# Gated attention with a mixture of experts on eight cores: eight experts' gate and up for all 512 tokens in one pass, one tangent for the shared gate, a new order of every engine

**Profiler page.** One profiled execution on the slowest core, in us unless ns is written; L12 is line 12 of the kernel. 1 busy time (PEld: TensorE's weight loads), 2 busy tenths in 40 slices (PEclk: granted clock), 3 DMA queues, 4 the chain that ended last, 5 costly groups with the idle time before them and its releaser, 6 DMA issues.

```text
span 135.3 us, 3280 instructions; the slowest of 8 cores (133.4 to 135.3 us)
## 1 busy us (share of the span) xinstructions
PE 125.4 (93%) x1199; PEld 116.4 (86%) x1199; DVE 99.2 (73%) x290; ACT 65.3 (48%) x157; POOL 59.6 (44%) x86
## 2 busy tenths in 40 slices
PE   6997966797999898999999999999999999999991
PEld 4656854794989787999899999999999999999991
DVE  1588779989999999878996867748756546555572
ACT  0547864446992849837725652433333243243230
POOL 5315534942592588874429593000133242424400
PEclk9999999999999999999999999999999999999999
DMA  3879966668949981760491000004700400500002
GB/s 98 148 184 308 290 185 173 142 176 206 297 93 188 300 323 54 199 191 7 78 252 63 0 0 0 5 5 136 256 6 0 155 0 0 160 2 0 0 0 78
DMA packets 8772, 16.09 MB, mean 119 GB/s; under 512 B 1234, under 2 KB 4532, under 8 KB 8756
## 3 DMA queue, kind: packets, MB, share of 16 engines
q1 hardware_dynamic: 8180, 15.62, 40.7%
q10 hardware_dynamic: 576, 0.26, 1.5%
HBM read 15.32 MB, written 0.56 MB: 117 GB/s over the span
## 4 chain that ended last, share of the span: by engine, by line
PE 65%; DVE 16%; DMA 7%; SPq 5%; issue 3%; ACT 2%; DVEq 0%
PE ffn_ps L835 17%; PE ffn_ps L837 16%; PE ffn_ps L836 16%; DMA raw<-in_weights 7%; PE att_ps L835 4%; PE att_ps L836 4%; PE att_ps L837 4%; DVE w_lo L727 4%; SPq L325 2%; DVE x_norm L673 1%; SPq L337 1%; PE att_ps L875 1%; DVE row_max L632 1%; DVE ffn_ps L763 1%; DVE stats L607 1%
## 5 line engine op out<-in xcount | busy, mean ns | idle before, releaser
L835 PE MATMUL ffn_ps<-x2t_hi,w_hi 128*128 128x256 f32 x172 | 49.5, 288 | 0.7 <-DVE x2t_lo L679 0.6
L837 PE MATMUL ffn_ps<-x2t_hi,w_lo 128*128 128x256 f32 x172 | 48.4, 281 | 0.0
L836 PE MATMUL ffn_ps<-x2t_lo,w_hi 128*128 128x256 f32 x172 | 48.4, 281 | 0.0
L454 POOL TENSOR_TENSOR act<-act,spread 128x256 f32<-128x256 f32 x31 | 23.8, 768 | 43.2 <-DVE act L734 41.4
L835 PEld LDWEIGHTS ffn_ps<-x2t_hi,w_hi 128*128 128x128 f32 x172 | 32.4, 188 | 1.7 <-issue 1.5
L837 PEld LDWEIGHTS ffn_ps<-x2t_hi,w_lo 128*128 128x128 f32 x172 | 32.4, 188 | 0.0
L836 PEld LDWEIGHTS ffn_ps<-x2t_lo,w_hi 128*128 128x128 f32 x172 | 32.4, 188 | 0.0
L571 ACT ACTIVATE h_hi<-ffn_ps 128x256 fp32r<-128x256 f32 (+1 forms) x43 | 16.4, 382 | 25.2 <-DVE ffn_ps L763 24.9
L564 ACT ACTIVATE act<-ffn_ps 128x256 f32<-128x256 f32 (+1 forms) x44 | 16.7, 383 | 20.5 <-PE ffn_ps L837 19.6
L763 DVE SCALAR_TENSOR_TENSOR ffn_ps<-act,ffn_ps 128x256 f32<-128x256 f32 (+1 forms) x43 | 18.1, 424 | 8.4 <-POOL act L454 8.2
L734 DVE SCALAR_TENSOR_TENSOR act<-act,ffn_ps 128x256 f32<-128x256 f32 (+1 forms) x44 | 18.2, 415 | 8.1 <-ACT act L564 7.8
(11 more groups left out here) (114 smaller groups left out, 185.1 us busy)
## 6 DMA issues: line engine op xcount, KB each, us to landing
raw<-in_weights SPq DMA_DIRECT2D x21, 384.0 KB, 6.6
spread<-combine_rows SPq DMA_DIRECT2D x8, 512.0 KB, 5.2
v_raw<-in_values SPq DMA_DIRECT2D x4, 264.0 KB, 7.2
k_block<-in_keys SPq DMA_DIRECT2D x12, 64.0 KB, 3.5
resid<-in_x SPq DMA_DIRECT2D x4, 128.0 KB, 3.8
out<-resid SPq DMA_DIRECT2D x4, 128.0 KB, 2.8
k_block<-in_keys ACTq DMA_DIRECT2D x4, 64.0 KB, 4.3
raw<-in_last_gate_up SPq DMA_DIRECT2D x1, 128.0 KB, 4.8
```

The lines of the kernel that those rows point to most:

```text
L454: nc.gpsimd.tensor_tensor(act[:, n % ACTS, :], act[:, n % ACTS, :], spread[:, quad % RING, e % QUAD, :], ALU.mult).then_inc(weighted, 1)
L835: nc.tensor.matmul(out_ap, a_hi, b_hi, start=first, stop=False, skip_group_check=True)
L836: nc.tensor.matmul(out_ap, a_hi, b_lo, start=False, stop=False, skip_group_check=True)
L837: return nc.tensor.matmul(out_ap, a_lo, b_hi, start=False, stop=last, skip_group_check=True)
```

**Old kernel.**

- time before, median of 3: 136.56 us (136.47 to 136.71)
- time of the profiled execution: 137.07 us
- its span, slowest core: 135.3 us (cores: 133.4 to 135.3)
- PE busy: 125.4 us, 93%
- DVE busy: 99.2 us, 73%
- ACT busy: 65.3 us, 48%
- POOL busy: 59.6 us, 44%
- weights read: 21 transfers of 384 KB, and one split in two
- chain that ended last: PE 65%, DVE 16%, DMA 7%, queue of SyncE 5%

**Computes.**

```python
# x: (64, 64, 256), ctx_2048: (64, 64, 256), float32; HEADS = 16, E = 16 experts of width 128, SH_F = 704
def _mha(q, k, v):
    B, Sq, D = q.shape
    Sk = k.shape[-2]
    hd = D // HEADS
    ...
    scores = jnp.einsum('bhqd,bhkd->bhqk', qh, kh) / math.sqrt(hd)
    ...
    scores = jnp.where(causal[None, None], scores, jnp.asarray(MASKED_BIAS, scores.dtype))
    attn = jax.nn.softmax(scores, axis=-1)
    out = jnp.einsum('bhqk,bhkd->bhqd', attn, vh)
    return out.transpose(0, 2, 1, 3).reshape(B, Sq, D)

def _L0_ffn_ref(hidden_states, w_router, w_gate, w_up, w_down, w_sh_gate, w_sh_up, w_sh_down, w_sh_expert_gate):
    ...
    router_logits = x @ w_router
    probs = jax.nn.softmax(router_logits, axis=-1)
    topk_w, topk_ids = jax.lax.top_k(probs, TOP_K)          # TOP_K = 4
    topk_w = topk_w / jnp.sum(topk_w, axis=-1, keepdims=True)
    combine = jnp.sum(jax.nn.one_hot(topk_ids, E, dtype=x.dtype) * topk_w[..., None], axis=1)
    g = jnp.einsum('th,ehf->tef', x, w_gate)
    u = jnp.einsum('th,ehf->tef', x, w_up)
    act = jax.nn.silu(g) * u
    act = act * combine[:, :, None]
    moe_out = jnp.einsum('tef,efh->th', act, w_down)
    sg = jax.nn.silu(x @ w_sh_gate) * (x @ w_sh_up)
    shared = sg @ w_sh_down
    gate = jax.nn.sigmoid(x @ w_sh_expert_gate)
    out = moe_out + gate * shared
    return out.reshape(b, s, h)

x = x + jnp.tanh(g_xattn[0]) * _L0_xattn_ref(_layernorm(x, axis=-1), ctx_2048, ctx_2048)
x = x + jnp.tanh(g_ffn[0]) * _L0_ffn_ref(_layernorm(x, axis=-1), ...)
```

**Patch.**

- The units are 36 in place of 44: chunks 0 to 13 (shared, and experts 0 to 7) for the first group; chunks 0 to 5 for the second; chunks 14 to 21 (experts 8 to 15) once for both groups, with gate and up matmuls 512 columns wide, each in a bank of its own, two pairs of banks in turn; then chunks 6 to 13 for the second group, over five banks. The down matmuls keep their shape and number, and so do all other matmuls of the model.
- Tanh, gate, combine weight, up and the two parts of a joint unit work on 512 elements each. Their buffer is the one that held the attention's probabilities, with room for four; the hidden parts have two slots of 512.
- The combine weights are loaded by unit: up to four experts of 256 tokens, or two of 512.
- The sigmoid of the shared gate is 0.5 + 0.5 tanh(x/2): one tangent on ScalarE, from logits copied in one operation, where before VectorE negated, the exponential followed, and VectorE added 1 and took a reciprocal. ScalarE no longer waits for the last of the four routing steps before its exponential.
- The order of every engine is new (that of TensorE is shown), and the zero matmuls are 75 in place of 79.

```diff
-TAIL = GROUPS * CHUNKS - 1
...
-HIDDEN = 4
 ACTS = 3
-QUAD, RING = 4, 2
-QUADS = EXPERTS // QUAD
+RING = 2
+BOTH = GROUPS * GROUP
+ROW = 2 * BOTH
...
+NARROW = SHARED_CHUNKS + 8
+UNITS = [(0, s) for s in range(NARROW)] + [(1, s) for s in range(SHARED_CHUNKS)] + \
+    [(None, s) for s in range(NARROW, CHUNKS)] + [(1, s) for s in range(SHARED_CHUNKS, NARROW)]
+TAIL = len(UNITS) - 1
+JOINT = NARROW + SHARED_CHUNKS
+LAST_NARROW = JOINT + CHUNKS - NARROW
+FIRST_OF = (0, NARROW)
+GATED_FROM = (SHARED_CHUNKS, JOINT)
+LAST_OF = (LAST_NARROW - 1, TAIL)
+
+SPREADS = [range(SHARED_CHUNKS + i, min(SHARED_CHUNKS + i + 4, NARROW)) for i in range(0, NARROW - SHARED_CHUNKS, 4)] + \
+    [range(i, min(i + 2, LAST_NARROW)) for i in range(JOINT, LAST_NARROW, 2)] + \
+    [range(i, min(i + 4, TAIL + 1)) for i in range(LAST_NARROW, TAIL + 1, 4)]
...
     "PE":
-        "mask:0 queries:0 score:0 queries:1 mask:1 score:1 turn0:0 turn1:0 value0:0 value1:0 turn0:1 turn1:1 "
-        "value0:1 value1:1 project:0 route:0 project:1 queries:2 gate_up:0 route:1 gate_up:1 weigh:0 "
-        "gate_up:2 weigh:1 mask:2 score:2 gate_up:3 down:0 gate_up:4 turn0:2 down:1 turn1:2 value0:2 value1:2 "
-        "queries:3 down:2 gate_up:5 gate_up:6 down:3 project:2 gate_up:7 route:2 down:4 gate_up:8 down:5 "
-        "weigh:2 mask:3 score:3 gate_up:9 gate_up:10 gate_up:11 down:6 down:7 down:8 gate_up:12 turn0:3 "
-        "gate_up:13 gate_up:14 turn1:3 down:9 down:10 value0:3 down:11 value1:3 down:12 gate_up:15 down:13 "
-        "gate_up:16 gate_up:17 down:14 project:3 gate_up:18 down:15 gate_up:19 gate_up:20 down:16 down:17 "
-        "route:3 gate_up:21 down:18 down:19 gate_up:22 gate_up:23 weigh:3 gate_up:24 down:20 gate_up:25 "
-        "down:21 down:22 gate_up:26 gate_up:27 gate_up:28 down:23 down:24 gate_up:29 gate_up:30 down:25 "
-        "gate_up:31 down:26 down:27 gate_up:32 down:28 down:29 gate_up:33 gate_up:34 gate_up:35 down:30 "
-        "down:31 down:32 gate_up:36 gate_up:37 down:33 gate_up:38 down:34 gate_up:39 gate_up:40 down:35 "
-        "down:36 gate_up:41 gate_up:42 down:37 gate_up:43 down:38 down:39 down:40 down:41 down:42 down:43",
+        "queries:0 mask:0 score:0 queries:1 mask:1 score:1 turn0:0 turn1:0 value0:0 value1:0 turn1:1 turn0:1 "
+        "value1:1 value0:1 project:0 queries:2 route:0 project:1 gate_up:0 route:1 gate_up:1 weigh:0 "
+        "gate_up:2 weigh:1 mask:2 score:2 down:0 gate_up:3 gate_up:4 turn0:2 down:1 value0:2 turn1:2 "
+        "gate_up:5 queries:3 value1:2 gate_up:6 gate_up:7 down:2 project:2 down:3 route:2 gate_up:8 down:4 "
+        "gate_up:9 weigh:2 down:5 mask:3 score:3 gate_up:10 down:6 down:7 gate_up:11 turn1:3 turn0:3 value1:3 "
+        "value0:3 down:8 gate_up:12 down:9 down:10 project:3 gate_up:13 down:11 route:3 gate_up:14 gate_up:15 "
+        "down:12 gate_up:16 down:13 gate_up:17 weigh:3 down:14 gate_up:18 gate_up:19 gate_up:20 down:15 "
+        "down:16 down:17 gate_up:21 down:18 down:19 gate_up:22 down:20 gate_up:23 down:21 gate_up:24 down:22 "
+        "gate_up:25 down:23 down:24 gate_up:26 gate_up:27 down:25 gate_up:28 gate_up:29 gate_up:30 down:26 "
+        "down:27 gate_up:31 gate_up:32 gate_up:33 gate_up:34 gate_up:35 down:28 down:29 down:30 down:31 "
+        "down:32 down:33 down:34 down:35",
...
-WARM = {("start", 0): 21, ("queries", 0): 6, ("score", 0): 8, ("turn0", 0): 8, ("value0", 0): 2, ("value1", 0): 2, ("turn0", 1): 5, ("turn1", 1): 4, ("value1", 1): 7, ("project", 0): 8, ("project", 1): 8}
+WARM = {("start", 0): 24, ("queries", 0): 3, ("score", 0): 5, ("turn0", 0): 8, ("turn1", 0): 1, ("value0", 0): 4, ("turn1", 1): 5, ("turn0", 1): 3, ("value0", 1): 6, ("project", 0): 8, ("project", 1): 8}
...
-    g, s = divmod(n, CHUNKS)
-    return EXPERTS * g + max(0, s - SHARED_CHUNKS + 1)
+    return sum(s >= SHARED_CHUNKS for _, s in UNITS[0:n + 1])
...
+def gate_up_banks(n):
+
+    if both(n):
+        return (("att", 0), ("att", 1)) if (n - JOINT) % 2 == 0 else (("ffn", 0), ("ffn", 1))
+    if n < JOINT:
+        return (("ffn", (2, 0, 1)[n % 3]),)
+    return ((("ffn", 2), ("att", 0), ("att", 1), ("ffn", 0), ("ffn", 1))[(n - LAST_NARROW) % 5],)
+
+
+def hidden_place(n):
+
+    if both(n):
+        return (n - JOINT) % 2, (0, 1)
+    if n < JOINT:
+        return n // 2 % 2, (n % 2,)
+    return (n - LAST_NARROW) // 2 % 2, ((n - LAST_NARROW) % 2,)
+
+
+def act_place(n):
+    return ("both", (n - JOINT) % 4) if both(n) else ("one", n % ACTS)
+
+
+def earlier(n, places):
+
+    own = set(places(n))
+    return max([i for i in range(n) if own & set(places(i))], default=None)
...
+def spread_of(n):
+
+    load = [n in r for r in SPREADS].index(True)
+    return load, n - SPREADS[load][0]
...
-        sums_ps = [[ffn_ps[:, DEPTH, p * D:(p + 1) * D] for p in range(GROUP_PAIRS)],
-                   [att_ps[:, 2 + p, 0:D] for p in range(GROUP_PAIRS)]]
+        sums_ps = [ffn_ps[:, 3, 0:D], ffn_ps[:, 3, D:2 * D], att_ps[:, 2, 0:D], att_ps[:, 3, 0:D]]
+
+        def gate_up_ps(n):
+
+            places = [(att_ps if name == "att" else ffn_ps)[:, b, :] for name, b in gate_up_banks(n)]
+            return places if both(n) else [places[0][:, 0:GROUP], places[0][:, GROUP:]]
+
+        def act(n):
+            kind, i = act_place(n)
+            return (act_both if kind == "both" else act_one)[:, i, :]
+
+        def hidden_part(n, part):
+
+            slot, halves = hidden_place(n)
+            return hidden[:, slot, part, halves[0] * GROUP:(halves[-1] + 1) * GROUP]
 
...
                              combine_t[:, g * GROUP_PAIRS:(g + 1) * GROUP_PAIRS, :])\
                     .then_inc(combine_stored, 16)
 
-            def load_spread(g, quad):
-                sp.wait_ge(combine_stored, 16 * (g + 1))
-                after(sp, weighted, QUAD * (QUADS * g + quad - RING + 1))
-                rows = combine_dram[g, quad * QUAD:(quad + 1) * QUAD, :].rearrange("e t -> (e t)")
-                sp.dma_start(spread[:, quad % RING, :, :].rearrange("p e t -> p (e t)"),
-                             rows.unsqueeze(0).broadcast_to([128, QUAD * GROUP]))\
-                    .then_inc(spread_loaded[quad % RING], 16)
+            def load_spread(load):
+                units = SPREADS[load]
...
+                if load >= RING:
+                    sp.wait_ge(weighted, expert_count(SPREADS[load - RING][-1]))
+                first = first_token(units[0])
+                rows = combine_dram[expert:expert + len(units), first:first + tokens]
+                sp.dma_start(spread[:, load % RING, 0:len(units) * tokens].rearrange("p (e t) -> p e t", t=tokens),
+                             rows.unsqueeze(0).broadcast_to([128, len(units), tokens]))\
+                    .then_inc(spread_loaded[load % RING], 16)
 
...
 
             def route_exp(p):
-                sc.wait_ge(route_step, 4 * (p + 1))
+                sc.wait_ge(route_step, 4 * p + 3)
+                after(sc, combined, 5 * p)
+                nc.scalar.activation(shared_tanh[:, :], logits[:, EXPERTS:COMBINE], ACT.Tanh, scale=0.5)\
+                    .then_inc(exps_made, 1)
                 nc.scalar.activation(exped[:, :], exponent[:, :], ACT.Exp).then_inc(exps_made, 1)
 
...
 
             def hidden_act(n):
-                rows, gate = hidden_rows(n % CHUNKS), gate_up_ps[n % DEPTH][0:hidden_rows(n % CHUNKS), 0, :]
-                after(sc, upped, n - ACTS + 1)
+                rows = hidden_rows(UNITS[n][1])
+                gate = gate_up_ps(n)[0][0:rows, :]
...
+                                        x2t_hi[:, :, where].bitcast(f32), ALU.subtract)\
                     .then_inc(x2t_lo_made, 1)
 
             def choose(p):
                 ve.wait_ge(routed, p + 1)
-                after(ve, combined, 6 * p)
+                after(ve, combined, 5 * p)
+                after(ve, exps_made, 2 * p)
                 if p == 0:
                     ve.wait_ge(fills_made, 1)
-                nc.vector.tensor_copy(logits[:, 0:EXPERTS], banks(p)["logits"][:, 0:EXPERTS])
-                nc.vector.tensor_scalar(exponent[:, EXPERTS:COMBINE], banks(p)["logits"][:, EXPERTS:COMBINE],
-                                        -1.0, None, ALU.mult).then_inc(logits_copied, 1)
...
-                ve.wait_ge(combined, 6 * p + 1)
-                ve.wait_ge(exps_made, p + 1)
+                ve.wait_ge(combined, 5 * p + 1)
+                ve.wait_ge(exps_made, 2 * (p + 1))
                 nc.vector.scalar_tensor_tensor(
-                    out=weighed[:, :], in0=exped[:, 0:EXPERTS], scalar=1.0, in1=chosen[:, :],
-                    op0=ALU.mult, op1=ALU.mult, accum_out=sums[:, 0:1]).then_inc(combined, 1)
-                nc.vector.tensor_scalar(sums[:, 1:2], exped[:, EXPERTS:COMBINE], 1.0, None, ALU.add)\
-                    .then_inc(combined, 1)
-                ve.wait_ge(combined, 6 * p + 3)
+                    out=weighed[:, :], in0=exped[:, :], scalar=1.0, in1=chosen[:, :],
```

(181 more changed lines are left out.)

55 lines of the change are left out of this document (26 added, 29 removed), and 82 rows, old and new, of the table ORDER.

**Predicted.** TensorE was taken as the bound from about 60 us to the end, with VectorE tighter before. The terms summed as 136.6 - 1.2 - 0.5 - 0.4 = 134.5 us, with a range of 132.2 to 137.3 us.

**After the run.** The edit cost 1.2% of the run time.

| | before | after |
|---|---|---|
| time | 136.56 us | 138.31 us |
| ratio, with its 95% interval | | 1.0118 (1.0087 to 1.0149) |
| profiled execution | 137.07 us | 138.55 us |
| spans by core | 133.4 to 135.3 us | 132.3 to 136.7 us |

The kernel became 1.2% slower where 1.5% faster was forecast. The page of the slowest core after: the span, busy time and count of the engines, and the granted clock in 40 slices.

A forecast was written before the change was run, and what follows sets the result against it.

The forecast's parts named there:

- TensorE is the bound from 60 us to the end: From about 60 us on, TensorE limits: from 70 to 80 us busy all 10 us, VectorE only 7.2 us.
- Before that VectorE is the tighter engine: Before about 60 us, VectorE is busy 9.0 to 9.7 us of 10, while TensorE has idle time.
- A tenth of a matmul is fixed cost, so halving 192 matmuls saves 1.2 us: Gate and up matmuls of eight experts: 96 fewer, at an estimated 0.012 us each, take 1.2 us off TensorE's saturated stretch.
- 0.5 us of idle time comes back before 60 us: New order, chunks 14 to 21 later and pairs 2 and 3 earlier, recovers about 0.5 us of TensorE idle time.
- A shorter routing gives 0.4 us: Two or three fewer small VectorE operations per routing, for which TensorE waits, give about 0.4 us.
- The chain of a joint unit is 5.1 us and just fits: Joint unit's ScalarE, GpSimd and VectorE steps take 5.1 us against 5.5 us of other TensorE work, holding by 0.4 us.
- The strongest way to the other side is that chain: Joint-unit chain of 6.5 us costs 0.5 us or more per unit; early routing waits add, giving 138 us; slower 0.22.

**Why the prediction was wrong.**

The forecast was 134.5 us, 2.1 us less; the kernel took 138.31 us, 1.2% more than before.

**Main cause.** The new order widens an idle stretch of TensorE, just before its first feed-forward matmul at 25 us, from 0.65 to 1.38 us, and takes a 0.38 us transposition out of it. On a third to half of the cores (23 of 48) the granted clock then falls to 0.5, the 1.2 GHz level, for 3 to 7 us; a core with 7 us of it took 2.6 us longer from the first gate-up matmul to the last matmul than one with none. One such core is enough, since the slowest core sets the time, and every execution of the changed kernel had three or more with a mean clock below 0.99. With 11 zero matmuls in the gap and nothing else changed, the clock stayed up on all 72 cores and the ratio went from 1.012 to 0.9987: 1.3%, or 1.8 us, is the clock alone. With the two steps put back where they stood (the low part of the input ahead of a weight part on VectorE, the transposition in the gap) it was 0.9940 and, a second time, 0.9947: another 0.5%, from a start 1.3 us earlier (23.6 us, mean of eight cores, in place of 24.9 us in the kernel before and in the changed one). And the kernel before, with 8 zero matmuls less at this place and nothing else changed, took 138.19 us. The loss is not the joint pass of eight experts. But even with the clock kept the changed kernel was only 0.1% below the one before, within noise, and 0.5 to 0.6% with the two steps put back, where 1.5% was forecast.

The Trainium skill, in "TensorE: Matmul & The Clock Gate", section "Part 1: The HAM clock gate", says that the clock is set by how busy TensorE has been recently, with a half and a full level. This fall agrees: 0.50 from the pause on or just behind it, and 1.00 ahead of it and again 3 to 7 us later. It also says that the number of matmuls at the low clock varies between runs of one kernel; here the same 1.38 us pause was followed by a fall on five of eight cores of one execution and on three of eight of another. The same section names a third value, 13/16 (81.2%), from a limit on the peak current of a whole die; the 0.81 stretch of the first profiled execution has this value, but only two of the four cores of its die showed it, and no run here shows what brought it.

**Step by step.**

- "TensorE is the bound from 60 us to the end": right. Its only waits there are up to 0.6 us in the joint units. "Before that VectorE is the tighter engine" held from 30 to 40 us (9.70 us busy to TensorE's 8.89) and not from 50 to 60 us (9.00 to 9.55).
- "A tenth of a matmul is fixed cost, so halving 192 matmuls saves 1.2 us": mis-sized; no row stood behind the tenth. A 512-column matmul takes 0.2333 us, two of 256 take 0.2388 us, 96 pairs give 0.53 us; narrow matmuls in the kernel with the two steps put back cost 0.5 us of span and 0.2 to 0.4 us of time.
- "0.5 us of idle time comes back before 60 us": half true. With the two steps put back, four of eight cores have 105.7 to 105.9 us from first gate-up to last matmul, against 106.3 us before; the other four have 106.5 to 107.0 us. Three of these wait 0.8 to 1.1 us near 48 us, the fourth 0.4 us at 29 us and again at 84 us. The slowest core is one of these. In the mean of eight cores the stretch is 106.3 us as before (106.1 us in the second profile), so nearly all the gain of this kernel is its earlier start.
- "A shorter routing gives 0.4 us": not isolated by a run. In the changed kernel, whose first gate-up starts when it did before, the 0.4 us wait for the combine weights of pair 1 is gone; with the start 1.3 us earlier, 0.2 to 0.4 us of it is there on six of eight cores.
- "The chain of a joint unit is 5.1 us and just fits": right. One took 5.0 us (tanh from 82.46 us, low part until 87.46 us on core 5), with 1.29 us for GpSimd's step, and the waits that it leaves are 0 to 0.6 us.
- "The strongest way to the other side is that chain": the wrong place. This is the step that failed, a term put at nothing without a reason: the stretch before the first gate-up. By leaving it out of the sum the prediction took the start and its clock as unchanged, though the diff moves a weight part ahead of the low part there and a transposition out of it, and though zero matmuls placed by hand stand in that stretch. The runs put it at 1.8 us of loss. The other side's 138 us lay near the measured 138.31 us by luck, since its mechanism, a chain of 6.5 us, did not occur.

**What stays open.** The 0.81 stretch on cores 6 and 7 of the first profiled execution (83 to 98 us) made core 7, which had no fall at 25 us, the slowest there: from the first to the last wide matmul these two cores took 35.0 us, the four cores without stretch or wait there 33.3 us, so it cost 1.7 us. The changed kernel came out at the same ratio without it, and the five other profiles of kernels with the wide matmuls do not show it, so it is no part of the main cause; what brought it was not found.

The uneven wait at 48 us was located (VectorE's small routing steps end with GpSimd's instructions, and the hidden low part stands behind them), but that one holds up the other was not tested, and moving the low part ahead only moved the wait and took 1.4 us more. This wait can be long: in the slowest execution with 11 more zero matmuls (141.44 us) it was 2.4 us on one core, whose clock was then 0.5 for some 10 us. The kernel with the two steps put back is also less even than the one before: 6 of its 19 executions took 137.9 to 145.8 us, while none of 59 of the kernel before took over 138.2 us.

**What to carry to other kernels.**

A reordering is to be read first at the places where the bound engine idles, above all where filler work keeps its clock: 0.7 us more of idle time cost 1.8 us here, as a third to half of the cores fell and the slowest core decides. Where filler matmuls are tuned to a gap, they have to be tuned again with the order, and the mean clock of every core is the first thing to compare. Making matmuls twice as wide is worth only the measured difference in distance, 0.0055 us a pair.

**What the runs showed of the hardware.**

- A pause of TensorE does not always cost its clock. The longer the idle time ahead of the first gate-up, the more cores had a mean clock below 0.99: none of 72 at 0.18 us, 31 of 472 at 0.65 us, 20 of 80 at 0.73 us, 45 of 120 at 1.38 us (wide and narrow matmuls together), 27 of 40 at 1.52 us. The length of this pause alone does not tell it: with the two steps put back there is no pause at this place, and 19 of 168 were below 0.99. In a profile of that kernel with narrow matmuls the clock fell at 22 us, behind 0.81 us of idle time before the first routing.
- Small VectorE instructions can take as long as a GpSimd instruction lasts: a copy of 4 elements took 0.16 us on one core and 0.77 us on another, where it ended at 48.38 us and a GpSimd instruction at about 48.32 us. The Trainium skill, in "SBUF — State Buffer", section "SBUF: two separate sides", describes a port pair shared by the two engines that one holds for a whole instruction while the other is blocked; these times agree, and no run took the GpSimd work away to show it alone.
